# Graph layer on one core: in the first edge phase the senders' rows are regrouped by DMA and turned by VectorE, TensorE turns only the receivers' rows

## The chip, the cores and the metric

One core of one Trainium2 chip runs the whole program, one launch. The number is the device time in microseconds (us) of an execution. Engines are named as the profile names them: PE (TensorE), DVE (VectorE), ACT (ScalarE), POOL (GpSimd), SP (SyncE, which here only issues DMAs).

## The reference

25,000 nodes and 12,500 edges, F = 256 features, float32. For each edge the receiver's row, the sender's row and the edge's own row are laid side by side (768 numbers) and go through two small networks of two layers each:

```python
feat = jnp.concatenate([x[dst], x[src], edge_attr], axis=1)          # 12500 x 768
h = silu(feat @ w_full1.T + b_full1) @ w_full2.T + b_full2
score = sigmoid(batchnorm(h, gamma_int, beta_int))                    # over all edges
m = silu(feat @ w_n1.T + b_n1) @ w_n2.T + b_n2
out = segment_sum(score * m, dst, num_segments=25000)
y = relu(x + batchnorm(out, gamma_bn, beta_bn))                       # over all nodes
return layernorm(x + y)
```

`dst` is sorted, `src` is not. The batch norm of `h` needs every edge before the first score exists, so the edges are gone through twice.

## The kernel before, in words

**Groups and pairs.** The edges are cut into 24 groups of 512 and a tail of 212. Two groups make a pair, an even and an odd one; 12 pairs run one after the other, the tail first. There are three phases: the first edge phase (h for all groups, m's first layer for the even ones; up to about 440 us), the second edge phase (the rest of m, scores, messages, sums and a scatter with addition into a table of nodes; up to about 730 us), and the node phase. The change is in the first.

**Features have to be turned.** A matmul wants the 768 features of a group along the partitions: six chunks k = 0 to 5 of 128 features by 512 edges (`x_hi`, `x_lo`; every float32 value is split into two float32r parts, and a product takes three matmuls). In memory an edge's row lies along one partition. Chunks 0 and 1 are the receiver's row, 2 and 3 the sender's, 4 and 5 the edge's own. The rows of x are fetched by POOL with indirect DMAs, one for 128 rows, into the tile `land`, which has two slots, so that a whole group's eight gathers (four for receivers, four for senders) can land while the group before is still being turned. PE turns chunks 0 to 3 with four 128x128 transposes each (`turn_chunk`, L906); ACT takes the high part out of PSUM (L493), DVE the low part (L668); for odd groups ACT also keeps a whole copy in `x32` (L497), which is stored to `x_dram` for the second phase. The edges' own rows go another way: SP loads them so that every quarter of the partitions (32 of them) holds one quarter of the features (L295), and DVE's transpose in 32x32 blocks (`turn_edges`, L719) writes chunks 4 and 5 straight into `x32`. The weights of these chunks are put in the same order of features by POOL (L439).

**The order on PE in a pair** is written out in `body`. Five stages: A, layer 1 of h for the even group (36 matmuls); B, layer 2 of h for the odd group of the pair before (12); C, layer 1 of m for the even group (36), and after each chunk k < 4 the turning of chunk k of the odd group; D, layer 2 of h for the even group (12); E, layer 1 of h for the odd group (36), with the turning of the next pair's even group in the same way.

**The order on the other queues** is written out too. POOL gathers for a group when PE has turned the last gathered chunk of the group two before it in the slot (`turned`). SP issues per pair, one after the other: two DMAs of zeros into the node table (L312), the edge rows of the next even group, in pairs 1 to 5 three stores of `units` (results kept for the second phase, L349), two stores of `x32` (L356), the edge rows of the next odd group, two rows of indices. DVE does, per pair: the count of equal receivers of earlier groups, `turn_edges` of the odd group, the split of the first layer's result for h (`split_h`), six `rest_chunk`s (the low parts), statistics, `turn_edges` and six `rest_chunk`s of the next even group.

## Time and profile before

| | |
|---|---|
| time, median of 3 runs | 971.36 us (969.65 to 973.38) |
| the profiled execution's own time | 970.78 us, of which 969.0 us are the span from its first to its last instruction |
| PE busy | 884.8 us, 91% |
| DVE busy | 649.3 us, 67% |
| ACT busy | 568.3 us, 59% |
| POOL busy | 411.5 us, 42% |
| mean granted TensorE clock | 0.967 |
| DMA | 220.91 MB, mean 228 GB/s |

The busy shares are averages over the three phases. The row of PE in the 40 slices has nothing but nines in the first edge phase, so the phase has to be read by itself: its chain of waits says what sets its length, and the windows of one pair say how much room the other engines and the DMA engines have.

### The profile page before, as it was taken

How to read it: one execution, taken by the hardware profiler on the slowest of the kernel's cores; microseconds unless marked ns; L12 is line 12 of the kernel's file. 1: busy time of each engine (PE TensorE's matmuls, PEld its weight loads, DVE VectorE, ACT ScalarE, POOL GpSimd, SP SyncE). 2: the span in 40 equal slices, each digit the busy share in tenths (PEclk: the TensorE clock that was granted, in tenths of full speed). 3: DMA queues.
4: the chain of work that ended last, by engine and by line, in shares of the span. 5: the costliest groups of instructions: out<-in, count | busy, mean ns of one | idle time of the engine just before them, and what ended most of it. 6: DMA issues, size and time to landing. Idle time of an engine off the chain costs nothing.

```text
span 969.0 us, 15112 instructions
## 1 busy us (share of the span) xinstructions
PE 884.8 (91%) x4878; PEld 737.7 (76%) x4878; DVE 649.3 (67%) x1704; ACT 568.3 (59%) x1273; POOL 411.5 (42%) x438
## 2 busy tenths in 40 slices
PE   4999999999999999999999999999606889899993
PEld 3888888888888888887888888888606668787772
DVE  3455565665657566568777777767405997888996
ACT  3344445435443543535767766567215995998997
POOL 5754363445436345300566666666560001223222
PEclk9999999999999999999999999999857999999997
DMA  7998898899669669832587888776459984998995
GB/s 167 249 274 233 253 290 261 246 251 305 158 191 293 191 181 245 244 103 77 127 196 179 208 207 190 180 187 112 58 76 348 421 324 157 363 348 308 347 336 236
DMA packets 166054, 220.91 MB, mean 228 GB/s; under 512 B 63717, under 2 KB 128499, under 8 KB 165995
## 3 DMA queue, kind: packets, MB, share of 16 engines
q1 hardware_dynamic: 137128, 157.54, 51.5%
q0 software_dynamic: 23488, 38.42, 20.3%
q10 hardware_dynamic: 5378, 24.29, 6.1%
q8 instruction: 21, 0.34, 0.1%
q14 instruction: 39, 0.31, 0.1%
HBM read 130.43 MB, written 89.78 MB: 227 GB/s over the span
## 4 chain that ended last, share of the span: by engine, by line
PE 57%; DMA 20%; POOL 13%; issue 5%; DVE 2%; ACT 2%; SPq 0%; POOLq 0%; ACTq 0%; DVEq 0%
PE bank L924 32%; POOL node_table L467 12%; DMA node_table<-sums,cur 10%; PE bank L932 8%; PE bank L1283 7%; DMA rest<-node_table 5%; PE bank L906 4%; DMA rest<-in_x 3%; PE bank L1294 2%; PE bank L1256 1%; PE bank L1290 1%; POOL land L428 1%; DMA xr<-in_x 1%; DMA g<-in_src 1%; DMA out_rows<-xr 1%
## 5 line engine op out<-in xcount | busy, mean ns | idle before, releaser
L428 POOL DMA_INDIRECT land<-in_x,cur x196 | 191.2, 976 | 58.9 <-issue 52.1
L467 POOL DMA_INDIRECT node_table<-sums,cur x98 | 160.5, 1637 | 118.8 <-DMA node_table<-sums,cur 60.4
L668 DVE TENSOR_TENSOR x_lo<-bank,x_hi 128x512 fp32r<-128x512 f32 (+1 forms) x102 | 68.1, 669 | 92.4 <-ACT x L497 49.6
L924 PE MATMUL bank<-x_hi,w1h_hi 128*128 128x512 f32 (+1 forms) x300 | 122.1, 407 | 0.7 <-DVE x_lo L668 0.7
L924 PE MATMUL bank<-x_hi,w1m_hi 128*128 128x512 f32 (+1 forms) x300 | 122.4, 408 | 0.0
L493 ACT ACTIVATE x_hi<-bank 128x512 fp32r<-128x512 f32 (+1 forms) x102 | 59.3, 583 | 104.9 <-PE bank L906 104.9
L924 PE MATMUL bank<-x_lo,w1h_hi 128*128 128x512 f32 (+1 forms) x300 | 117.6, 392 | 0.0
L924 PE MATMUL bank<-x_hi,w1h_lo 128*128 128x512 f32 (+1 forms) x300 | 117.4, 391 | 0.0
L924 PE MATMUL bank<-x_hi,w1m_lo 128*128 128x512 f32 (+1 forms) x300 | 116.5, 388 | 0.0
L924 PE MATMUL bank<-x_lo,w1m_hi 128*128 128x512 f32 (+1 forms) x300 | 115.8, 386 | 0.0
L1283 PE MATMUL bank<-work,rest 128*128 128x128 f32 x680 | 86.4, 283 | 7.3 <-DMA rest<-in_x 4.1
L1283 PEld LDWEIGHTS bank<-work,rest 128*128 128x128 f32 x680 | 79.9, 195 | 16.1 <-issue 8.0
L514 ACT ACTIVATE g<-bank,b1c 128x512 f32<-128x512 f32 (+1 forms) x50 | 30.9, 670 | 89.1 <-PE bank L924 89.1
L601 ACT ACTIVATE sums<-bank 128x1024 f32<-128x1024 f32 (+2 forms) x26 | 25.2, 974 | 85.0 <-PE bank L1037 52.1
L1310 POOL TENSOR_SCALAR rest<-rest,row_rstd,row_shift 128x256 f32<-128x256 f32 x63 | 34.5, 557 | 87.5 <-DVE row_shift L1428 87.5
L1037 PE MATMUL bank<-msg_hi,same 128*128 128x256 f32 x243 | 61.6, 291 | 9.6 <-DVE msg_lo L797 8.9
L924 PEld LDWEIGHTS bank<-x_hi,w1h_lo 128*128 128x128 f32 x300 | 56.9, 190 | 13.3
L924 PEld LDWEIGHTS bank<-x_hi,w1h_hi 128*128 128x128 f32 x300 | 57.0, 190 | 12.2 <-DVE x_lo L668 1.1
L1389 DVE SCALAR_TENSOR_TENSOR rest<-bank,rest 128x256 f32<-128x256 f32 x160 | 66.1, 416 | 0.0
L423 POOL COPY cur<-idx 128x8 int32<-128x8 int32 (+1 forms) x25 | 4.7, 188 | 144.2 <-PE bank L906 136.2
L924 PEld LDWEIGHTS bank<-x_hi,w1m_lo 128*128 128x128 f32 x300 | 56.3, 188 | 12.2
L924 PEld LDWEIGHTS bank<-x_lo,w1h_hi 128*128 128x128 f32 x300 | 57.1, 190 | 11.0
(196 smaller groups left out, 2144.8 us busy)
## 6 DMA issues: line engine op xcount, KB each, us to landing
node_table<-zero SPq DMA_DIRECT2D x25, 1024.0 KB, 11.1
rest<-node_table SPq DMA_DIRECT2D x34, 640.0 KB, 11.2
rest<-in_x SPq DMA_DIRECT2D x32, 640.0 KB, 6.9
out_rows<-rest ACTq DMA_DIRECT2D x30, 640.0 KB
x_turned<-x SPq DMA_DIRECT2D x22, 768.0 KB, 4.4
x<-x_turned SPq DMA_DIRECT2D x22, 768.0 KB, 4.3
land<-in_edge_attr SPq DMA_DIRECT2D x96, 128.0 KB, 6.2
drow<-in_dst SPq DMA_DIRECT2D x48, 256.0 KB, 5.8
```

Source lines behind the costliest of these rows:

```text
L428: pool.indirect_dma_start(out=land[0:r, slot, kind, t, :], out_offset=None, in_=x, in_offset=bass.IndirectOffsetOnAxis(ap=cur[0:r, slot, k ...
L467: pool.indirect_dma_start(out=table, out_offset=bass.IndirectOffsetOnAxis(ap=cur2[0:r, g % 2, t:t + 1], axis=0), in_=sums[0:r, g % 2, t, : ...
L493: act.activation(x_hl[0][:, k, 0:n], bank[:, TURN + k % 2, 0:n], ACT.Copy).then_inc(hi_ready, 1)
L514: act.activation(g32[:, c, 0:n], bank[:, first + c, 0:n], ACT.Silu, bias=b1c[:, H, c:c + 1]).then_inc(silu_h, 1)
L668: dve.tensor_tensor(x_hl[1][:, k, 0:n], bank[:, TURN + k % 2, 0:n], x_hl[0][:, k, 0:n].bitcast(F32), ALU.subtract).then_inc(lo_ready, 1)
L906: last = pe.transpose(bank[:, TURN + k % 2, t * P:t * P + r], land[0:r, slot, kind, t, half * P:(half + 1) * P], ident[0:r, 0:r])
L924: last = pe.matmul(bank[:, first + c, 0:n], w[wi][:, k, c * P:(c + 1) * P], x_hl[vi][:, k, 0:n], start=(k == 0 and j == 0), stop=(k == KC ...
L932: last = pe.matmul(bank[:, L2 + c, 0:n], w[wi][:, k, c * P:(c + 1) * P], v[vi][:, k, 0:n], start=(i == 0), stop=(i == 3 * MC - 1))
L1037: last = pe.matmul(edge_banks(FRONT)[0:ra, a, :], same[0:rows[b], odd, same_at[b] + a * P:same_at[b] + a * P + ra], msg_hl[v][0:rows[b], b ...
L1283: pe.matmul(z[0:n, i * P:(i + 1) * P], turned_t[:, i * n:(i + 1) * n], diag[:, h * P:(h + 1) * P], start=(not whole and i * P % 512 == 0), ...
L1310: last = pool.tensor_scalar(y, y, one(row_rstd, q, j), one(row_shift, q, j), ALU.mult, ALU.add)
L1389: dve.scalar_tensor_tensor(out=xs[:, row(j)], in0=z[0:n, row(j)], scalar=0.0, in1=xs[:, row(j)], op0=ALU.max, op1=ALU.add, accum_out=one(r ...
```

## The change

It does five things in the first edge phase.

- `KX`, the number of chunks that PE turns in a full group, goes from 4 to 2: the receivers' alone.
- The senders' rows land in a tile `land_s`. SP waits until the group's four gathers have landed and copies them inside SBUF, with eight DMAs of 64 KB, into a tile `quarters` (`sender_rows`): each quarter of the partitions then holds 128 of the 512 features of sender and edge together. The edge rows are loaded into the other two quarters, with two DMAs of 256 KB in place of four of 128 KB. DVE turns all four chunks from `quarters` into `x32` (`turn_x`), four block transposes a group in place of two.
- `quarters` has two slots, but the gathered rows now have one tile for receivers (`land_d`) and one for senders (`land_s`), without a second slot. POOL gathers a group's senders when the senders of the group before have been copied away (`bounced`), and then its receivers when PE has turned the receivers of the group before. For the very first full group both land in `x32`.
- SP's order has eight copies more after each load of edge rows; the stores of `x32` and `units` stay behind the even group's copies, and the first store of `x32` waits for two chunks of ACT in place of three.
- At the start the weights of chunks 2 to 5 are reordered, half by DVE and half by POOL, and PE starts on the first weight matrix without waiting for the second. The tail's senders are reordered by two copies on DVE and its six chunks are still turned by PE.

```diff
+            quarters = sa("quarters", [P, 2, GE // SQ, F // 2])
-            land = sa("land", [P, 2, 3, TG, F])
+            land = [sa("land_d", [P, TG, F]), sa("land_s", [P, TG, F])]
+        def rows_home(i, kind):
+            if is_first(i, 2) and i == 1:
+                return x32[:, MC * kind:MC * kind + MC, :].rearrange("p k e -> p (k e)").rearrange("p (t f) -> p t f", f=F)
+            return land[kind]
-        KX = 2 * F // P
+        KX = F // P
...
+            def sender_rows(p, odd):
+
+                i = at(p, odd)
+                slot = i % 2
+                sp.wait_ge(land_s_in[slot], 64 * p + 96 if odd else 64 * p + 64)
+                to = quarters[:, slot, :, :].rearrange("p (t b) w -> p t b w", b=P // SQ)
+                for a in range(2):
+                    for b in range(P // SQ):
+                        sp.dma_start(to[a * SQ:(a + 1) * SQ, :, b, :],
+                                     rows_home(i, 1)[b * SQ:(b + 1) * SQ, :, a * P:(a + 1) * P]).then_inc(bounced[slot], 16)
...
+            sender_rows(0, 0)
             sp.wait_ge(turned, KC)
             edge_rows(group(0, 1), 0)
+            sender_rows(0, 1)
...
-                    sp.wait_ge(e_turned, e_turned_to(at(p, 0), KC - 1))
+                    sp.wait_ge(x_turned, x_turned_to(at(p, 0), KC - 1))
                     edge_rows(group(p + 1, 0), 1)
+                    sender_rows(p + 1, 0)
...
-                    sp.wait_ge(e_turned, e_turned_to(at(p, 1), KC - 1))
                     edge_rows(group(p + 1, 1), 0)
+                    sender_rows(p + 1, 1)
...
+def order_weights(eng, b):
+            for c in range(MC):
+                eng.tensor_copy(w1_ord[:, b, c, :].rearrange("p (k a i) -> p k a i", a=P // SQ, i=SQ),
+                                w1_raw[:, b, c, F:3 * F].rearrange("p (a k i) -> p k a i", a=P // SQ, i=SQ)).then_inc(w_ordered[b], 1)
...
             def gather(p, odd):
+                if n == 2:
+                    pool.wait_ge(tail_ordered, len(TAIL))
+                elif n > 2:
+                    pool.wait_ge(bounced[(n - 1) % 2], 128 * (n // 2))
+                if n >= 2:
+                    pool.wait_ge(turned, turned_to(n - 2, 0))
...
+                rows_in(1, land_s_in)
+                if n > 1:
+                    pool.wait_ge(turned, turned_to(n - 1, KX - 1))
+                rows_in(0, land_d_in)
...
-            def turn_edges(p, odd):
+            def turn_x(p, odd):
+                dve.wait_ge(edges_in[slot], 32 * p + 32 + (TAIL_E if odd else 0))
+                dve.wait_ge(bounced[slot], 128 * p + 128)
                 for k in range(KX, KC):
+                    if p > 0:
+
+                        dve.wait_ge(spilled[k // HALF], 16 * p)
+                    if i > 1:
+
+                        dve.wait_ge(lo_ready, KC * (i - 1) + k + 1)
+                    else:
+
+                        dve.wait_ge(turned, KC)
                     dve.transpose(x32[:, k, :].rearrange("p (s j) -> p s j", j=SQ),
+                                  quarters[:, slot, :, (k - KX) * SQ:(k - KX + 1) * SQ]).then_inc(x_turned, 1)
```

SP in a pair with stores of `units`, before (`land` takes the edge rows, `node_table` the zeros, `x_turned` is the store of `x32`):

```order
L312 DMA node_table<-zero 2048x1x128 x2
L295 DMA land<-in_edge_attr 32x16x64 [waits e_turned]
L295 DMA land<-in_edge_attr 32x16x64 x3
L349 DMA unit_dram<-units 128x1024 [waits silu_m,taken_h]
L349 DMA unit_dram<-units 128x1024 x2
L356 DMA x_turned<-x 128x1536 [waits x32_ready]
L356 DMA x_turned<-x 128x1536 [waits e_turned,x32_ready]
```

and the same place in the changed kernel:

```order
L332 DMA node_table<-zero 2048x1x128 x2
L305 DMA quarters<-in_edge_attr 32x16x128 [waits x_turned]
L305 DMA quarters<-in_edge_attr 32x16x128
L323 DMA quarters<-land_s 32x4x128 [waits land_s_in1]
L323 DMA quarters<-land_s 32x4x128 x7
L372 DMA unit_dram<-units 128x1024 [waits silu_m,taken_h]
L372 DMA unit_dram<-units 128x1024 x2
L378 DMA x_turned<-x 128x1536 [waits x_turned,x32_ready]
L378 DMA x_turned<-x 128x1536 [waits x_turned]
```

The eight copies out of `land_s`, and the wait for the gathers that they hold, now stand between the zeros and the stores.

POOL for one group in the first edge phase, before:

```order
L423 COPY cur<-idx 128x8 [waits turned]
L428 DMA land<-in_x,cur 128x256 [waits cur_ready]
L428 DMA land<-in_x,cur 128x256 x7
```

and in the changed kernel (`land_s` first, then `land_d`):

```order
L457 COPY cur<-idx 128x8 [waits turned,bounced0]
L462 DMA land_s<-in_x,cur 128x256 [waits cur_ready]
L462 DMA land_s<-in_x,cur 128x256 x3
L462 DMA land_d<-in_x,cur 128x256 [waits turned]
L462 DMA land_d<-in_x,cur 128x256 x3
```

One wait for a group became two: the senders hang on SP's copies, the receivers on PE's turning of the group just before.

DVE at the start, from the tail's low parts to the first full group's, before:

```order
L668 TENSOR_TENSOR x_lo<-bank,x_hi 128x212 [waits hi_ready] x6
L719 STREAM_TRANSPOSE x<-land 128x512 [waits land_e1]
L719 STREAM_TRANSPOSE x<-land 128x512
L678 CAST g_hi<-g 128x212 [waits silu_h] x2
L681 TENSOR_TENSOR g_lo<-g,g_hi 128x212 [waits ghi_ready] x2
L668 TENSOR_TENSOR x_lo<-bank,x_hi 128x512 [waits hi_ready] x4
```

and in the changed kernel:

```order
L708 TENSOR_TENSOR x_lo<-bank,x_hi 128x212 [waits hi_ready] x6
L761 STREAM_TRANSPOSE x<-quarters 128x512 [waits turned,bounced1,edges_in1]
L761 STREAM_TRANSPOSE x<-quarters 128x512 [waits turned] x3
L718 CAST g_hi<-g 128x212 [waits silu_h] x2
L721 TENSOR_TENSOR g_lo<-g,g_hi 128x212 [waits ghi_ready] x2
L708 TENSOR_TENSOR x_lo<-bank,x_hi 128x512 [waits hi_ready] x2
```

All low parts of the first full group now stand behind transposes that wait for its senders' copies.

## Rows read from the trace of the kernel before

**Rows 1.** Chain of waits, two pairs: start us, us, engine and line

```profile
99.13 11.20 PE bank L924 x48
...
269.66 11.20 PE bank L924 x48
280.86 2.75 PE bank L932 x12
283.61 1.38 PE bank L924 x6
284.99 0.44 PE bank L906 x4
...
290.92 2.77 PE bank L924 x12
293.69 2.75 PE bank L932 x12
```

**Rows 2.** Chain of waits, the step into the second edge phase

```profile
474.38 2.40 PE bank L1037 x20
478.56 1.56 POOL node_table L467
```

**Rows 3.** Windows of two pairs: length, busy us by engine, clock, DMA share, GB/s

```profile
99.10:133.20 34.10, 34.10 (x166) 27.89 (x165) 20.71 (x44) 15.48 (x26) 16.01 (x18) 1.00 0.89 256
269.60:303.70 34.10, 34.10 (x166) 27.90 (x165) 20.71 (x44) 15.48 (x26) 16.01 (x18) 1.00 0.77 214
```

**Rows 4.** Timeline of POOL, start and one pair

```profile
17.47 0.99 POOL L428 DMA_INDIRECT land<-in_x,cur  x1 [0.27 <-POOL cur L423]
21.27 0.94 POOL L428 DMA_INDIRECT land<-in_x,cur  x1 [0.31 <-issue]
120.92 0.97 POOL L428 DMA_INDIRECT land<-in_x,cur  x1 [0.27 <-POOL cur L423]
129.70 0.95 POOL L428 DMA_INDIRECT land<-in_x,cur  x1 [0.30 <-issue]
```

**Rows 5.** Chain of waits, the start

```profile
26.27 3.53 DMA land<-in_x,cur
29.80 0.05 issue
...
33.80 9.73 PE bank L924 x48
```

**Rows 6.** Timeline of SP, start and two pairs

```profile
21.00 1.43 SPq L308 DMA_DIRECT2D drow<-in_dst  x3
26.79 1.93 SPq L295 DMA_DIRECT2D land<-in_edge_attr  x4
92.52 6.05 SPq L312 DMA_DIRECT2D node_table<-zero  x2
98.62 7.77 SPq L295 DMA_DIRECT2D land<-in_edge_attr  x4
113.83 1.65 SPq L349 DMA_DIRECT2D unit_dram<-units  x3
119.76 2.15 SPq L356 DMA_DIRECT2D x_turned<-x  x2
```

**Rows 7.** Timeline of DVE, start and one pair

```profile
29.70 0.66 DVE L681 TENSOR_TENSOR g_lo<-g,g_hi 128x212 fp32r<-128x212 f32 x2
331.31 1.29 DVE L688 BATCH_NORM_STATS2 h_stats<-units 128x6 f32<-128x512 f32 x2 [0.91 <-ACT units L535]
332.51 1.29 DVE L719 STREAM_TRANSPOSE x<-land 128x512 f32<-128x512 f32 x2
```

**Rows 8.** DMA queues, 100 to 104 us: packets, MB, share of 16 engines

```profile
q1 hardware_dynamic: 2626, 1.34, 111.1%
q0 software_dynamic: 21, 0.02, 1.5%
```

**Rows 9.** DMA queues, 106 to 110 us

```profile
q0 software_dynamic: 163, 0.47, 60.7%
q1 hardware_dynamic: 1492, 0.38, 58.0%
```

**Rows 10.** DMA queues, 122 to 126 us

```profile
q1 hardware_dynamic: 708, 1.11, 77.8%
q0 software_dynamic: 63, 0.19, 24.4%
```

**Rows 11.** DMA issues of the page: count, KB each, median us to landing

```profile
x_turned<-x SPq DMA_DIRECT2D x22, 768.0 KB, 4.4
land<-in_edge_attr SPq DMA_DIRECT2D x96, 128.0 KB, 6.2
unit_dram<-units SPq DMA_DIRECT2D x15, 512.0 KB, 3.6
```

More of the change, by code:

```diff
@@ L445, in edges_pool @@
                                base=0, pattern=[[-1, P]], channel_multiplier=1).then_inc(c_mask, 1)
-            for p in range(-1, NP - 1):
-                if p >= 0:
-                    pool.wait_ge(turned, turned_to(at(p, 0), KX - 1))
-                    gather(p + 1, 0)
-                pool.wait_ge(turned, turned_to(at(p, 1), KX - 1))
-                gather(p + 1, 1)
+            gather(0, 1)
+            for p in range(1, NP):
+                gather(p, 0)
+                gather(p, 1)
             pool.wait_ge(idx_step, 5)
@@ L734, in edges_dve @@
                 count_earlier(p - 1, 1)
-                turn_edges(p, 1)
+                turn_x(p, 1)
                 split_h(p, 0)
@@ L890, in edges_pe, with turn_chunk @@
                     if layer == 1 and k >= KX:
[L891 to L892 removed]
+                        pe.wait_ge(w_ordered[b], c + 1)
+                        part = w1_ord[:, b, c, (k - KX) * P:(k - KX + 1) * P]
                     last = pe.transpose(bank[:, TURN + u % 4, c * P:(c + 1) * P], part, ident[:, :])
                 last.then_inc(w_turned, 1)
[L896 removed]
+            def turn_chunk(i, rows, slot, rows_in, k):
@@ L897, in turn_chunk @@
                 if k == 0:
-                    pe.wait_ge(land_x[slot], rows_in)
-                if k == KX:
-                    pe.wait_ge(land_e[slot], edges_in)
-                if not (is_first(i, 1) and k < 2):
-                    pe.wait_ge(lo_ready, KC * i + k - 1)
-                kind, half = divmod(k, F // P)
-                for t, r in enumerate(rows):
-                    last = pe.transpose(bank[:, TURN + k % 2, t * P:t * P + r],
-                                        land[0:r, slot, kind, t, half * P:(half + 1) * P], ident[0:r, 0:r])
+                    pe.wait_ge(land_d_in[slot], rows_in)
@@ new lines, in turn_chunk @@
+                if is_first(i, 1):
+                    if k == KX:
+                        pe.wait_ge(tail_ordered, len(TAIL))
+                        pe.wait_ge(edges_in[0], TAIL_E)
+                    if k >= 2:
+                        pe.wait_ge(lo_ready, k - 1)
+                elif is_first(i, 2):
+                    pe.wait_ge(lo_ready, KC - 1 + k)
+                else:
+                    pe.wait_ge(lo_ready, KC * (i - 1) + k + 1)
+                for t, r in enumerate(rows):
+                    if k < KX:
+                        part = rows_home(i, 0)[0:r, t, k * P:(k + 1) * P]
+                    else:
+                        part = tail_ord[0:r, t, k - KX, :, :].rearrange("p a i -> p (a i)")
+                    last = pe.transpose(bank[:, TURN + k % 2, t * P:t * P + r], part, ident[0:r, 0:r])
```

103 lines of the change are left out of this document (50 added, 53 removed).

## The prediction, made before the changed kernel had run

> **What bounds the kernel now.** I read the chain of waits first. Through the first edge phase it names PE alone: in each pair the matmuls of stages E and A in one run of 11.20 us, B with 2.75, then C with 1.38 to 1.40 for six matmuls and 0.44 for four transposes in turn [rows 1]. The windows say the same: PE is busy for all of the 34.10 us of a pair, at full granted clock, while DVE has 20.71, ACT 15.48, POOL 16.01 [rows 3]. So in this phase a microsecond taken off PE is a microsecond of the program, as long as nothing else becomes late. The step into the second phase hangs on PE as well: the scatter that begins at 478.56, from where POOL leads the chain, is preceded by PE's sums of 474.38 [rows 2]. What the first phase gives, the end therefore gets; nothing that the change adds runs in the second or third phase. The one resource near its limit is the DMA engines: their share is 0.89 in a pair with stores of `units`, 0.77 in one without [rows 3].
>
> **What goes from PE.** 24 groups lose two turned chunks each, 48 chunks of 0.44 us [rows 1]. Two of them belong to the first full group and lie in the start, where PE waits for gathered rows anyway; 46 x 0.44 = 20.2 us count. A pair shrinks from 34.10 to 34.10 - 4 x 0.44 = 32.34 us.
>
> **What the other engines get.** DVE turns two more chunks a group. Two took 1.29 us [rows 7], so a pair's four more are 2.6: 20.71 + 2.6 = 23.3 of 32.34 us. ACT loses the copies of chunks 2 and 3 of odd groups. Low parts that came out of PSUM now come out of SBUF, at the same size; I cost that at nothing. All this lies beside PE. Gathers on POOL stay 16 a pair.
>
> **The start.** The first full group's senders are gathered first: their four DMAs start from 17.47 to 21.27 [rows 4], and the last gather of the eight took 3.53 us from its start to landing [rows 5]; so senders are there at 21.27 + 3.5 = 24.8. SP is free by then (its indices end at 22.4). Eight copies: the lower bound of an issue is 1.93 / 4 = 0.48 us, that is 3.9 in all [rows 6]; landing some 3 us behind the last start, 24.8 + 3.4 + 3 = 31.2. Then DVE: four transposes 2.6, the tail's split 1.3 (two copies and two subtractions, of which the latter are 0.66 [rows 7]), one low part 0.7: 35.8. Before, the run of 48 matmuls in 9.73 us that holds the first stage A starts at 33.80, twelve of them being the tail's last short ones, so A started near 35.0. The start costs 0.8; PE stands still for about 1.5 us just ahead, and a slower issue (1.5 us a copy instead of 0.48) would add 8. I take +1.2, range 0 to 6. The waits on the first weight matrix bring nothing, since PE is later held by the gathers until 29.80 anyway [rows 5].
>
> **The steady state.** I put time 0 at the start of A. In the new pair B starts at 8.4, C at 11.2, D at 20.4, E at 23.1. Each gathered tile has one slot now, so there are two chances to be late.
>
> (a) The even group's receivers. PE turns the last receiver chunk of the odd group at 11.2 + 1.38 + 0.44 + 1.40 + 0.44 = 14.9. POOL starts its four gathers at 15.1 and, at one in 1.25 us ((129.70 - 120.92) / 7, [rows 4]), the last at 18.9. With 3.5 us to landing they are there at 22.4. PE wants them behind the first chunk of E, at 23.1 + 1.4 = 24.5: 2.1 us to spare, where before there was a whole stage. The odd group's receivers are asked for at about 26.8 and wanted at 32.3 + 12.6 = 44.9, with plenty to spare.
>
> What moves beside (a) decides. Before, the stores of `units` went out 11.9 us after A began (113.83 [rows 6] against 99.13 + 12 x 0.233 = 101.93, since the first 12 of the 48 matmuls still are stage E [rows 1]), the stores of `x32` at 17.8 (119.76 [rows 6]). Now both stand behind the even group's sender copies. Zeros take 6.05 us of SP's issue [rows 6] and about 6 of the queue (1.34 MB in 4 us, [rows 8]), and while they ran the gathers moved 0.02 MB in 4 us: they stand nearly still [rows 8]. Next to the stores of `x32` and the beginning of edge rows the gathers moved 0.19 MB in 4 us [rows 10], next to edge rows 0.47 [rows 9], of the 0.5 MB that four gathers hold. So I follow: zeros from about 1 to 8; senders of the even group landed at about 10; copies issued to 14.5; then in pairs 1 to 5 stores of `units` at 14.5 to 16 and of `x32` at 16 to 18.5, together 3 MB, which at 0.4 MB a us last till about 23. The receivers' gathers fall right into these: till 23 they get 0.25 to 0.3 MB (0.05 a us beside stores, more before), the rest takes 2 us more, landing about 25.5 against 24.5. I take 1 us late in each of five pairs: +5 us, bounds 0 and 5 x 3 = 15. In the pairs without stores of `units` 1.5 MB end near 20.5 and the gathers still land by about 23.5: nothing.
>
> (b) The round trip. Senders of a group are gathered only when those before are copied: 3.8 us from first to last start, 3.5 to landing, 8 x 0.48 = 3.9 of copies, 3 to landing: 14.2 us a group, 28.4 a pair, under 32.34. It is not on PE's path as long as that holds. DVE's `turn_x` of the odd group (about 5) and of the even group (behind the statistics, near 25.4, [rows 7]) find the copies landed at about 2 and 17. The latter also waits for both stores of `x32`, landed by about 24 to 26; a low part would then be out at 29 against a need at 32.3. That is 3 us of cover.
>
> The DMA engines carry 8 x 128 more pieces of 512 bytes a group and 2048 pieces of 256 bytes become 1024 of 512. Zeros (512 bytes) went at 2626 packets in 4 us, 656 a us, alone [rows 8], so the added 1024 cost 1.6 us of the queue a group and the halved count of edge pieces gives about as much back. The share of 0.89 x 34.10 = 30.3 us stays about 30 in a pair of 32.34.
>
> **Sum.** 970.8 (profiled execution) - 20.2 + 1.2 + 5 = 956.8. The median of the runs lies 0.6 above that execution: 957.4, I say 957.
>
> **Rivals.**
>
> 1. Nothing is late in the steady state. For it: 0.47 MB in 4 us beside the edge rows, with both queues near 60% [rows 9]; if stores leave the gathers as much, receivers land at 22.4 to 23. Against it: rows 8 and 10. Result 970.8 - 20.2 + 1.2 + 0.6 = 952.4.
> The Trainium skill, page "DMA: Bandwidth & Descriptors", section "Queues, rings and completion order", says that each engine goes round robin between its queues, one packet at a time; by that gathers would not be starved and this rival would be the result. Rows 8 show 21 packets against 2626, which speaks against an even turn here.
>
> 2. Slower than before: the round trip of the one slot sets the pair. Its place is (b). If a copy's landing takes what an edge DMA of 128 KB takes, 6.2 us [rows 11], the round is 3.8 + 3.5 + 3.9 + 6.2 = 17.4 us, 34.8 a pair against 32.34: +2.5 in each of 10 to 11 pairs, 952.4 + 26 = 978; with copies issued at the 7.77 / 4 = 1.9 us of an edge DMA behind zeros [rows 6] it is far more. It decides from a round of 16.2 us on. For it: gathers issued under zeros gain nothing for 4 us or more. Against it: the copies of 64 KB are issued into a queue that has just been drained, and stores of 512 KB landed in 3.6 us.
> The same page, section "Rules for kernel authors", warns that transfers under 64 KB are mostly overhead and should be made large; the sixteen copies a pair are at that size, which weighs for this rival, and no row here has such a copy.
>
> 3. No difference: (a) is late by about 1.5 us in all 11 pairs, since the copies themselves hold up the gathers too: 952.4 + 16 = 969.
>
> 4. DVE, in order, stands in `turn_x` until `x32` is stored in the pairs with `units`, and PE gets low parts 1 to 2 us late on top of (a): 962 to 966.
>
> **How the numbers follow.** Forecast 0.40 (own range 953.5 to 961), rival 1 0.20, rival 4 0.12, rival 3 0.14, rival 2 0.14. Faster by over 0.5%, about what a measurement here can tell from no change, is below 966.5: forecast, rivals 1 and 4, 0.72. Within 0.5%: rival 3, 0.14. Slower: rival 2, 0.14. The range reaches from rival 1 with a start that costs less, and some stalled PE time less than thought, 949, to between rivals 3 and 2, 973; it leaves out most of rival 2 and little below.
>
> **What would show it.** In the profile after: 16 transposes a pair on PE and pairs of 32.3 us where nothing is late; in pairs 1 to 5 PE idle about 1 us in front of a transpose of `land_d` in stage E, released by the gathers; none, or under 0.5 us, in pairs 6 to 10; the first A near 36; POOL waiting for `bounced` without PE waiting behind. Wrong would be it if PE idled in front of layer 1 for DVE, if pairs were alike with and without stores of `units`, or if a sender copy took over 5 us to land.

## The result: slower, and the profile after

The changed kernel takes 993.52 us (median of 4 runs, 991.54 to 1001.43) against 972.37 us of the kernel before beside it (969.65 to 976.0): ratio 1.0217, interval 1.0176 to 1.0257. 957 us was forecast, so the sign is wrong. The profiled execution took 995.34 us, span 993.6. In one kernel of the experiments, the one without zeros and stores of `units`, two of ten runs (991.78 and 996.21 us) were in a slower state of the chip and its time leaves them out.

| | after | how it stands to before |
|---|---|---|
| PE busy | 877.3 us | 7.5 less, though 20 were taken off |
| DVE busy | 676.9 us | 27.6 more |
| POOL, ACT busy | 411.2 and 558.9 us | 0.3 less, and 9.4 less |
| mean granted TensorE clock | 0.954 | was 0.967 |
| DMA | 233.51 MB, mean 235 GB/s | 12.6 MB more |

The chain of waits, by engine and by what was worked on:

```profile
DMA 39%; PE 19%; POOL 19%; issue 9%; SPq 9%; ACT 2%; DVE 2%; POOLq 0%; ACTq 0%; DVEq 0%
DMA land_s<-in_x,cur 13%; POOL node_table L505 11%; DMA node_table<-sums,cur 10%; SPq L323 9%; PE bank L1339 6%; POOL land_s L462 6%; PE bank L980 6%; DMA quarters<-land_s 5%; DMA rest<-in_x 5%; DMA rest<-node_table 3%; PE bank L988 2%; PE bank L1350 2%; ACT work L1527 1%; DMA x_turned<-x 1%; PE bank L1346 1%
```

Four entries that did not lead before are one loop: gathers of senders issued (POOL `land_s`), landing (DMA `land_s`), eight copies issued (SPq L323), landing (DMA `quarters`). In order of time, where [rows 1] had nothing but PE (start us, us, what):

```profile
98.75 0.20 POOL cur L457
...
102.98 8.36 DMA land_s<-in_x,cur
111.34 0.02 issue
111.36 0.59 SPq L323
...
115.85 3.71 DMA quarters<-land_s
119.56 0.06 issue
119.61 0.20 POOL cur L457
...
123.84 6.55 DMA land_s<-in_x,cur
...
135.01 3.21 DMA quarters<-land_s
138.22 0.06 issue
138.28 0.20 POOL cur L457
```

One round, from one `cur` to the next, is 20.9 us, the next 18.7: 39.5 for two groups, and a pair has two groups. The windows of that pair and of its pieces, then of one without stores of `units` (columns as in [rows 3]):

```profile
99.20:138.30 39.10, 34.35 (x147) 27.24 (x146) 23.10 (x48) 14.56 (x24) 15.79 (x18) 0.91 0.94 248
105.00:109.00 4.00, 0.00 (x0) 0.00 (x0) 2.12 (x4) 1.94 (x4) 3.01 (x4) 0.75 1.04 225
109.00:112.00 3.00, 2.59 (x6) 2.11 (x7) 3.00 (x6) 1.66 (x3) 0.00 (x0) 0.50 1.04 251
112.00:115.00 3.00, 3.00 (x11) 2.30 (x11) 3.00 (x12) 0.00 (x0) 0.00 (x0) 0.70 0.44 89
115.00:118.00 3.00, 3.00 (x14) 2.43 (x13) 3.00 (x10) 0.00 (x0) 0.00 (x0) 1.00 0.49 107
270.00:305.20 35.20, 35.20 (x162) 28.67 (x161) 25.40 (x57) 14.65 (x24) 16.48 (x18) 1.00 0.91 241
```

PE is idle for 4.75 us of the 39.10, and what it does in 34.35 takes 32.3 at full clock: after the idle stretch the granted clock is 0.50, the lower level of 1.2 GHz, and a 512-column matmul starts every 0.43 us in place of 0.233. A stall of 4.5 us costs another 2.

What PE and DVE wait for between 50 and 470 us (us in total, times, longest):

```profile
PE bank L980 <- DVE x_lo L708: 25.2, 8, 6.5
PE bank L963 <- DMA land_d<-in_x,cur: 3.0, 4, 1.2
DVE x L761 <- DMA x_turned<-x: 70.5, 22, 7.8
```

So the loop reaches PE through two more links. SP issues the stores of `x32` behind the even group's copies, DVE's transposes wait for these stores, and the low parts (`x_lo`) stand behind the transposes.

The time from the first matmul of stage C to that of the next pair, for the eleven such pairs, shows where the first phase went (read from PE's timeline of each kernel):

| kernel | pairs, us | first C / last C at |
|---|---|---|
| before | 34.1 each | 44.7 / 419.9 |
| after | 33.5 40.3 40.3 37.3 35.8 40.7 32.3 32.9 33.7 33.9 34.1 | 48.9 / 443.6 |

In these two traces the start lost 4.2 us and the pairs 19.6, together 23.8; the spans differ by 24.6. Against the forecast (first C at 45.9, eleven pairs of 32.34 and 5 us late, 360.7) the start missed by 3.0 and the pairs by 34.0, of 38.5 in all.

### The profile page after: what moved, and what is told of

It is laid out like the page before. It is cut to its first block, busy times and chain, and to the rows that moved or that the text cites. A ratio compares the mean times of both kernels' runs of the same rounds, so it can differ in the third digit from the quotient of the medians.

```text
span 993.6 us, 14980 instructions
## 1 busy us (share of the span) xinstructions
PE 877.3 (88%) x4686; PEld 725.0 (73%) x4686; DVE 676.9 (68%) x1756; ACT 558.9 (56%) x1251; POOL 411.2 (41%) x436
## 2 busy tenths in 40 slices
DMA packets 168359, 233.51 MB, mean 235 GB/s; under 512 B 16868, under 2 KB 130802, under 8 KB 168298
## 4 chain that ended last, share of the span: by engine, by line
DMA 39%; PE 19%; POOL 19%; issue 9%; SPq 9%; ACT 2%; DVE 2%; POOLq 0%; ACTq 0%; DVEq 0%
DMA land_s<-in_x,cur 13%; POOL node_table L505 11%; DMA node_table<-sums,cur 10%; SPq L323 9%; PE bank L1339 6%; POOL land_s L462 6%; PE bank L980 6%; DMA quarters<-land_s 5%; DMA rest<-in_x 5%; DMA rest<-node_table 3%; PE bank L988 2%; PE bank L1350 2%; ACT work L1527 1%; DMA x_turned<-x 1%; PE bank L1346 1%
## 5 line engine op out<-in xcount | busy, mean ns | idle before, releaser
L980 PE MATMUL bank<-x_hi,w1h_hi 128*128 128x512 f32 (+1 forms) x300 | 125.4, 418 | 30.5 <-DVE x_lo L708 30.3
L980 PE MATMUL bank<-x_lo,w1h_hi 128*128 128x512 f32 (+1 forms) x300 | 121.1, 404 | 0.0
L980 PE MATMUL bank<-x_hi,w1h_lo 128*128 128x512 f32 (+1 forms) x300 | 120.8, 403 | 0.0
L980 PE MATMUL bank<-x_hi,w1m_hi 128*128 128x512 f32 (+1 forms) x300 | 120.1, 400 | 0.0
L761 DVE STREAM_TRANSPOSE x<-quarters 128x512 f32<-128x512 f32 x96 | 61.1, 686 | 81.5 <-DMA x_turned<-x 70.5
L462 POOL DMA_INDIRECT land_d<-in_x,cur x94 | 91.1, 969 | 51.7 <-PE bank L963 26.5
L528 ACT ACTIVATE x_hi<-x 128x512 fp32r<-128x512 f32 x96 | 59.9, 631 | 87.3 <-DVE x L761 51.8
L462 POOL DMA_INDIRECT land_s<-in_x,cur x94 | 91.3, 972 | 27.9 <-issue 21.6
L702 DVE TENSOR_TENSOR x_lo<-x,x_hi 128x512 fp32r<-128x512 f32 x96 | 63.4, 691 | 26.4 <-ACT x_hi L528 25.0
L639 ACT ACTIVATE sums<-bank 128x1024 f32<-128x1024 f32 (+2 forms) x26 | 25.2, 974 | 82.7 <-PE bank L1093 49.9
L980 PEld LDWEIGHTS bank<-x_lo,w1h_hi 128*128 128x128 f32 x300 | 59.6, 199 | 12.3
```

What stands on the lines that cost most here:

```text
L462: pool.indirect_dma_start(out=rows_home(n, kind)[0:r, t, :], out_offset=None, in_=x, in_offset=bass.IndirectOffsetOnAxis(ap=cur[0:r, slot, ...
L528: act.activation(x_hl[0][:, k, :], x32[:, k, :], ACT.Copy).then_inc(hi_ready, 1)
L639: last = act.activation(sums[0:r, g % 2, ts, :], edge_banks(FRONT)[0:r, ts, :], ACT.Copy)
L702: dve.tensor_tensor(x_hl[1][:, k, :], x32[:, k, :], x_hl[0][:, k, :].bitcast(F32), ALU.subtract).then_inc(lo_ready, 1)
L761: dve.transpose(x32[:, k, :].rearrange("p (s j) -> p s j", j=SQ), quarters[:, slot, :, (k - KX) * SQ:(k - KX + 1) * SQ]).then_inc(x_turned, 1)
L980: last = pe.matmul(bank[:, first + c, 0:n], w[wi][:, k, c * P:(c + 1) * P], x_hl[vi][:, k, 0:n], start=(k == 0 and j == 0), stop=(k == KC ...
```

## The experiments

The expectations speak of theories. A: the senders' round trip is slow since its gathers are starved by zeros and stores. B: the stores of `x32` stand behind the even group's copies in SP's order, and DVE, in order, waits for them. C: the copies themselves are too long. D: the receivers' gathers, with one slot, are late.

**What PE gained.** The kernel before, with one of four transposes left in chunks 2 and 3 (nothing else changed; three quarters of their edges are not turned).

```diff
-                for t, r in enumerate(rows):
+                for t, r in enumerate(rows[0:1] if k >= 2 and len(rows) == TG else rows):
```

> The kernel before, with only one of the four transposes of PE in chunks 2 and 3 of the full groups; three quarters of the senders' turned features are left out. It measures the term PE by itself, with no copies and no new waits. If 0.44 us a chunk is right, 46 x 0.33 = 15.2 us go, the pairs fall from 34.1 to 32.8 us and the kernel to about 0.984 of the kernel before. If a transpose is partly hidden, the gain is under 10 us.

Measured 961.55 us, ratio 0.9863 (0.9815 to 0.9912). All pairs take 32.8 us: 1.3 less for 12 transposes, 0.11 each, as [rows 1] said. The term of 0.44 us a chunk stands. The ratio expected was 0.984, inside the interval.

**The order of SP.** Four kernels move transfers and keep all of them: zeros of the pairs 0 to 5 put off to the last pair and behind it; the even group's copies behind the stores; the stores of `x32` ahead of those of `units`; the stores of `units` behind the odd group's senders' landing.

```diff
-                zeros(2 * p)
-                zeros(2 * p + 1)
+                more_zeros(0 if p <= OUT else 2 if p < NP - 1 else 8)
```

> The changed kernel, but the zeros of the node table, two DMAs of 1 MB a pair, are taken out of pairs 0 to 5 and issued at the end of the first edge phase. Theory A (the senders' gathers stand still while zeros and stores fill the queue, so the round gather - copies - next gather takes 19 us a group and PE waits 3 to 6.5 us in each of pairs 1 to 5): half of the starvation is gone, pairs 1 to 5 fall from 37.3 to 39.7 us to about 34 or 35, the kernel to about 975. Theory B (the stores of x32 stand behind the even group's copies in SP's order and DVE, in order, waits for them): zeros only push the copies a little, pairs 1 to 5 lose 1 us, the kernel stays near 988. Theory C (the eight copies themselves, 5.1 us of issue and 2 to 4 of landing, are what is too long): no change beyond 2 us.

```diff
                     edge_rows(group(p + 1, 0), 1)
-                    sender_rows(p + 1, 0)
                 if 0 < p <= OUT:
...
+                    sender_rows(p + 1, 0)
                     edge_rows(group(p + 1, 1), 0)
```

> The changed kernel, but SP issues the even group's eight copies behind the stores of units and of x32 instead of ahead of them. Theory B: DVE no longer waits 7 us for the stores of x32, PE's waits in pairs 1 to 5 go, about 975. Theory A: the stores go out earlier but now the copies are what comes late, bounced comes 5 to 8 us later, the next gathers with it, and the kernel is as slow or slower, 990 to 1010. Theory C: like A, no gain.

```diff
                     sender_rows(p + 1, 0)
+                if p < NP - 1:
+                    sp.wait_ge(x32_ready, KX * p + KX)
+                    for half in range(2):
...
                 if 0 < p <= OUT:
```

> The changed kernel, but SP issues the two stores of x32 ahead of the three stores of units, both still behind the even group's copies. Theory B (DVE, in order, waits for the stores of x32, and that wait is what PE sees): these stores land 4 us earlier in pairs 1 to 5, PE's waits of 3 to 6.5 us go nearly, about 975. Theory A (the round gather, landing, eight copies, next gather sets the pair at 2 x 19 us in pairs 1 to 5, and DVE's wait is only where it shows): the round has the same transfers in it, PE waits elsewhere, C to C stays 36 to 40 us in pairs 1 to 5, the kernel within 5 us of the changed one.

```diff
                     edge_rows(group(p + 1, 1), 0)
+                    sp.wait_ge(land_s_in[0], 64 * (p + 1) + 96)
+                    if 0 < p <= OUT:
...
                     sender_rows(p + 1, 1)
```

> The changed kernel with SP's copies; only the three stores of units of pairs 1 to 5 are moved: SP issues them when the odd group's senders have landed, just ahead of that group's eight copies, whose 5 us of issue then cover them. Theory A: the odd group's senders land in 4 to 5.5 us instead of about 8.4, the copies start 1.8 us later, so each of pairs 1 to 5 gains 1 to 2 us, and the stores of x32 land sooner: 980 to 987. Theory B: DVE's wait for x32 goes as in e6, PE waits for land_d instead, about 990. Theory C: unchanged, 993.

| order | us | ratio | interval |
|---|---|---|---|
| zeros late | 993.06 | 1.0187 | 1.0115 to 1.026 |
| stores first | 1015.61 | 1.0421 | 1.035 to 1.0492 |
| `x32` first | 996.25 | 1.0255 | 1.0202 to 1.0308 |
| `units` behind | 992.28 | 1.0181 | 1.0135 to 1.0226 |

No order brings the kernel back. Theory A had 975 us for the late zeros and 980 to 987 for `units` behind, and both came out at the changed kernel's time; B had about 975 for the second and the third. The wait changes its name: in the changed kernel PE waits for `x_lo`, with the stores of `x32` first for `land_d`. From the waits of that kernel (us in total, times, longest):

```profile
PE bank L964 <- DMA land_d<-in_x,cur: 23.6, 8, 4.4
```

PE's waits for `x_lo` are down to 4.6 us there, and the time is the same. That speaks against B as the cause. It also shows the receivers' single slot right behind: with `units` behind, PE waits 19.9 us for `land_d`, with all the stores first 37.0, where the changed kernel has 3.0. So theory A alone does not account for these four; D takes over where A's wait is eased. With the zeros late the first phase is 14.5 us shorter than in the changed kernel (last C at 429.1) and all of it is given back: nine zeros then go out from 424.78 to 453.7, and two waits that end on them or on the loads behind them are these (between 440 and 490 us):

```profile
POOL cur L505 <- DMA node_table<-zero: 68.5, 1, 68.5
ACT x_hi L609 <- DMA x<-x_turned: 11.8, 1, 11.8
```

**Less to move.** The stores of `units`, and their loads in the second phase, cut to 32 of 1024 columns (results are lost); that and the zeros late; half of the sender copies left out from pair 1 on (half of the senders' features are stale).

```diff
-                        sp.dma_start(unit_dram[p - 1, q], units[:, home_first(p - 1), q, :, :]
-                                     .rearrange("p c e -> p (c e)")).then_inc(stored, 16)
+                        sp.dma_start(unit_dram[p - 1, q][:, 0:32], units[:, home_first(p - 1), q, 0, 0:32]).then_inc(stored, 16)
```

> The changed kernel, but of the three stores of units a pair in pairs 1 to 5 (512 KB each) only 16 KB are stored and later loaded; the rest of these results is left out. Theory A: 1.5 MB less stand before the odd group's senders, whose gathers land in 4 to 5 us instead of 8.4, pairs 1 to 5 fall to 34 or 35 us, about 975. Theory B: the stores of x32 land about 4 us earlier, PE's waits of 3 to 6.5 us nearly go as well, about 975; so this run does not part A from B but says whether the stores of units are what sets pairs 1 to 5 apart from 6 to 10 (33.7 us). Theory C: pairs 1 to 5 still over 37 us.

> The changed kernel with the zeros of pairs 0 to 5 moved to the end of the phase (as in e1) and the stores of units cut to 16 KB (as in e3, so most of these results are left out). Its first edge phase is what tells; the late zeros cost some 15 us behind it, as in e1. Theory A: with both kinds of large transfers gone the gathers of senders land in 3.5 to 5 us, the round is 14 to 15 us and C to C is 32.3 to 33 us in pairs 1 to 5. Theory C (the copies are too long by themselves): C to C stays over 34 us.

```diff
-                for a in range(2):
+                for a in range(2 if p == 0 else 1):
```

> The changed kernel, but from pair 1 on only four of the eight copies of senders' rows in a group are made; half of the senders' features are left out. Theory C: each round is 2.6 us shorter, a pair 5.2, so pairs 1 to 5 gain all of PE's waits: about 972. Theory A: the gathers still land after 8 us, each pair gains only 2 us or so, about 983. Theory B: the stores of x32 are issued 2.6 us earlier, 2.6 a pair in five pairs, about 980.

973.56 us (0.9999, interval 0.9968 to 1.0031), 976.7 (1.0033, 0.9999 to 1.0066) and 979.04 (1.0047, 1.0008 to 1.0086). Taking away any of the traffic helps by 14 to 20 us, so this does not tell stores from copies. (In the first, 18.4 of the 20 are gained by the last C, at 425.2.) Theory A had 32.3 to 33 us for the pairs 1 to 5 of the second, and it comes near: the pairs 0 to 5 take 32.3 to 34.3 us; PE is busy for nearly all of their time, and the DMA engines have room (late zeros take the gain back later, PE idle for 7.41 us at 456.56):

```profile
50.00:240.00 190.00, 187.15 (x856) 151.44 (x855) 129.58 (x271) 85.10 (x140) 91.48 (x103) 1.00 0.77 191
```

**ACT copies in place of SP.** Eight activations with Copy do what eight DMAs did. In the first kernel SP's order is kept, in the second zeros and `units` go behind the odd group's senders, and ACT's second half of the even copies stands behind `silu_of_m`.

```diff
+                        act.activation(to[a * SQ:(a + 1) * SQ, :, b, :],
+                                       rows_home(i, 1)[b * SQ:(b + 1) * SQ, :, a * P:(a + 1) * P], ACT.Copy).then_inc(bounced[slot], 1)
```

> The changed kernel, but the senders' rows are moved into quarters by ACT, with eight copies of 32 partitions x 512 a group, instead of by SP's eight DMAs; ACT makes those of the odd group at the start of stage A and those of the next even group behind chunk 1 in stage C. All results are the full ones. Theory A: the copies take 8 x 0.63 = 5 us and no landing, no 1 MB a pair of DMA, and the round is 3.8 + 4 to 8 + 5 = 13 to 17 us; the stores of x32 no longer stand behind the copies. Pairs fall to 32.3 to 34 us and the kernel to 953 to 965, faster than the kernel before. Theory C: the same, since it takes the DMA copies away. Theory D (the gathers of receivers with one slot are the limit): pairs with stores of units stay 1 to 2 us above 32.3 with PE waiting for land_d, about 965. If ACT becomes late instead, PE waits for high parts and the kernel is over 972.

> ACT makes the copies, as in e8, with two repairs. ACT makes four of the next even group's eight copies behind chunk 1 and four only behind the first layer of m, so that PE's wait of 1.54 us a pair for that layer's result goes. And SP issues the stores of x32 and the edge rows first and the stores of units and the zeros only once the next odd group's senders have landed, where of the gathers only the odd group's receivers, with 10 us to spare, are still on their way. Theory A (large transfers that meet a gather with one slot are what costs): PE's waits for land_d of 0.9 to 2.4 us go too, pairs fall from 35.3 to 32.4 to 33.5 us, the kernel to 952 to 962, faster than the kernel before. Theory D (a receivers' gather asked for at 14.9 and wanted at 24.5 is too late whatever runs beside it): pairs stay at 33.5 to 34.5, the kernel at 965 to 975.

989.69 us (1.0166, 1.0124 to 1.0208) and 999.8 (1.0246, 1.0209 to 1.0282); theory A had 953 to 965 and 952 to 962. No copy is a DMA any more, the pairs are even (35.1 to 35.9 us with one of 38.3, and 35.1 to 37.3), and still slow. From the waits of PE, the first kernel's two and the second's one:

```profile
PE bank L983 <- ACT units L548: 16.9, 11, 1.5
PE bank L966 <- DMA land_d<-in_x,cur: 13.7, 11, 2.4
```

```profile
PE bank L969 <- DMA land_d<-in_x,cur: 30.0, 11, 3.2
```

PE no longer waits for `x_lo` in either. In the first, ACT with its copies is a wait of its own, 1.5 us a pair; the rest, and all of it in the second, are the receivers' gathers. So the copies by DMA are not the whole cause (C), but these two do not try the senders' round either: they show what the receivers' single slot can cost. In the second, POOL can ask for the even group's receivers only when PE has turned the odd group's and they land while stores of `x32` and edge rows move. First and last of the four on POOL's timeline, then PE's (start us, us, what; in brackets the idle time ahead and what ended it):

```profile
307.78 0.94 POOL L448 DMA_INDIRECT land_d<-in_x,cur  x1 [2.91 <-PE bank L969]
...
311.53 0.94 POOL L448 DMA_INDIRECT land_d<-in_x,cur  x1 [0.30 <-issue]
```

```profile
319.71 0.65 PE L969 MATMUL bank<-ident,land_d 128*128 128x128 f32 x4 [2.58 <-DMA land_d<-in_x,cur]
```

From the last issue to PE's start it is 8.2 us. What all these kernels share is a gather that takes 6 to 8 us, with half a pair to do it in.

**Two landing slots.** The memory is dealt out the other way: two slots each for `land_d` and `land_s`, one for `quarters`; the receivers' and senders' gathers wait for the group two before. Edge rows of the even group then wait for DVE's turning of the odd one, those of the odd group go behind the indices. The first kernel keeps SP's copies, the second gives them to ACT.

```diff
-            land = [sa("land_d", [P, TG, F]), sa("land_s", [P, TG, F])]
-            quarters = sa("quarters", [P, 2, GE // SQ, F // 2])
+            land = [sa("land_d", [P, 2, TG, F]), sa("land_s", [P, 2, TG, F])]
+            quarters = sa("quarters", [P, 1, GE // SQ, F // 2])
...
-                    pool.wait_ge(bounced[(n - 1) % 2], 128 * (n // 2))
+                    pool.wait_ge(bounced[slot], 128 * ((n - 1) // 2))
...
-                if n > 1:
-                    pool.wait_ge(turned, turned_to(n - 1, KX - 1))
```

> The same slots as in the run with ACT's copies (two for receivers, two for senders, one for quarters), but the copies are still SP's eight DMAs. SP: zeros, edge rows and copies of the next even group, units, x32, indices, edge rows and copies of the next odd group. Everything is computed. It takes the single slot away and leaves the copies' way. Theory A/D (the single landing slots turn every slow gather into idle time of PE): most of the 20 us of loss goes, pairs of 32.3 to 34, 957 to 972 us. Theory C (eight copies by DMA, 5.1 us of issue and 2 to 4 of landing, now held in one slot of quarters, are what is late): 985 or more, PE waiting for x_lo behind DVE, DVE behind quarters<-land_s. Theory B (x32 stores behind the even copies): DVE waits for x_turned<-x, PE idle on x_lo of 1 to 4 us in pairs 1 to 5, 970 to 985.

> Against the changed kernel: the memory is dealt out the other way round. The gathered rows get two slots for receivers and two for senders again, quarters keeps one. ACT makes the eight copies (from SBUF to SBUF, before its high parts), so SP has none to issue, and a group's gathers wait only for the group two before it. SP issues zeros first, then the edge rows of the next even group, units, x32, indices, the edge rows of the next odd group. Everything is computed. Theory D/A (what is late is late because each landing tile has one slot and so half a pair in which to be fetched beside 3 to 4.5 MB of other transfers): gathers now have a whole pair of room, no idle time of PE on land_d, pairs of 32.3 to 33 us except where ACT's copies or high parts are late, 952 to 962 us, faster than the kernel before by 1 to 2%. Theory C (the transfers and copies are too much for the pair in any order): pairs stay at 34 or more with PE waiting for x_lo in front of layer 1, 968 or more. Rival: ACT is the new wait, since its copies stand ahead of silu_m: 1 to 2 us a pair on ACT, 965 to 980.

With SP's copies 965.99 us (12 runs, 0.9918, 0.9891 to 0.9945), with ACT's 955.42 us (7 runs, 0.9802, 0.9769 to 0.9834). Both came out where theory A had them (957 to 972, and 952 to 962), and the second beats the changed kernel and the one before. Its pairs are 32.3 us, all eleven, which is the 32.34 of the forecast; the chain and two windows, one with and one without stores of `units`:

```profile
111.46 2.75 PE bank L988 x12
114.21 1.38 PE bank L980 x6
115.60 0.44 PE bank L963 x4
```

```profile
98.00:130.30 32.30, 32.30 (x150) 26.33 (x149) 22.53 (x49) 24.15 (x41) 16.30 (x18) 1.00 0.91 277
259.50:291.80 32.30, 32.30 (x149) 26.34 (x148) 22.54 (x49) 24.15 (x41) 16.29 (x18) 1.00 0.78 228
```

PE is the chain again, at full clock. ACT's copies cost 0.63 us each, 9.6 a pair more busy time than in the changed kernel, all beside PE. And the gathers are no faster than there; from its DMA issues of 60 to 400 us (count, median us to landing):

```profile
land_d<-in_x,cur POOLq DMA_INDIRECT x84, 5.1
land_s<-in_x,cur POOLq DMA_INDIRECT x80, 6.1
```

The changed kernel has 4.1 and 6.4 in the same window. What differs is the time that they may take, since POOL asks for a group when the group two before it has left its slot.

With SP's copies nine of the eleven pairs take 32.3 to 32.5 us and two 36.1. There B is seen: a store of `x32` lands after 9.18 us and DVE stands in front of its transpose, PE in front of `x_lo`. The chain around the first of the two, and the timeline of DVE:

```profile
125.93 9.18 DMA x_turned<-x
...
135.77 1.27 DVE x L758 x2
```

```profile
132.90 0.71 DVE L758 STREAM_TRANSPOSE x<-quarters 128x512 f32<-128x512 f32 x1 [4.48 <-DMA x_turned<-x]
```

**Which of the slots.** That kernel with the single slot put back as a wait on POOL: for the senders, for the receivers, for both. SP's order and the one slot of `quarters` stay.

```diff
-                    pool.wait_ge(bounced[slot], 128 * ((n - 1) // 2))
+                    pool.wait_ge(bounced[(n - 1) % 2], 128 * (n // 2))
```

> The kernel with two landing slots and SP's copies, with one wait on POOL put back: the senders of a group are gathered only when the senders of the group before have been copied away, as with one slot. Everything is computed. Theory A (the round trip of the senders, gather 6.5 to 8.4 us to land, 5.1 of issue, 2 to 4 of landing, is what sets the slow pairs): most of the loss comes back, 983 to 995 us, PE waits for x_lo in front of layer 1, 3 to 5 us a pair. Theory D (the receivers' slot is the cause): stays at 964 to 972.

```diff
                 rows_in(1, land_s_in)
+                if n > 1:
+                    pool.wait_ge(turned, turned_to(n - 1, KX - 1))
                 rows_in(0, land_d_in)
```

> The same kernel with the other wait put back instead: the receivers of a group are gathered only when PE has turned those of the group before. Everything is computed. Since POOL works in order, the next senders stand behind this wait too. Theory A: little, 966 to 975 us. Theory D: PE waits 2 to 5 us a pair for land_d in stage E, 980 to 995. By the sum of the prediction, part (a): 5 us, in the pairs with stores of units alone.

> Both waits put back, with SP's order and the one slot of quarters kept. Everything is computed. If the two single slots explain the changed kernel, the time is at 985 to 997 us, as the changed kernel's 993; if SP's order (edge rows of the odd group behind the stores and the indices, copies of the even group only after turn_x of the odd one) had a part in it, it differs by more than 5 us from that: below 985, the order of the changed kernel had a part in the loss.

| single slot for | us | ratio | interval | last C at |
|---|---|---|---|---|
| none | 965.99 | 0.9918 | 0.9891 to 0.9945 | 412.9 |
| receivers | 972.2 | 0.9976 | 0.9947 to 1.0005 | 420.8 |
| senders | 1000.76 | 1.0286 | 1.0248 to 1.0324 | 450.2 |
| both | 1001.1 | 1.0287 | 1.0253 to 1.032 | 451.1 |

In this order of SP the senders' slot alone costs 35 us, the receivers' alone 6, and beside the senders' nothing more. Expected were 983 to 995 for the senders, 966 to 975 for the receivers and 985 to 997 for both; the two kernels with the senders' wait are slower than that. From the waits of the kernel with one senders' slot, between 50 and 470 us:

```profile
POOL cur L456 <- DMA quarters<-land_s: 168.5, 21, 10.0
DVE x L758 <- DMA x_turned<-x: 75.0, 22, 8.7
PE bank L977 <- DVE x_lo L705: 31.8, 10, 6.8
```

and the receivers' case, a typical pair of its second half (timeline of PE):

```profile
300.49 0.65 PE L962 MATMUL bank<-ident,land_d 128*128 128x128 f32 x4 [1.26 <-DMA land_d<-in_x,cur]
```

The last kernel has the changed kernel's two waits and takes 7.6 us more than its 993.52. SP's order and the one slot of `quarters` differ together there; which of them it is was not tried. With one slot of `quarters` the copies also wait for DVE, so the 35 us are the price of the senders' slot in this kernel; the changed kernel with nothing but a second senders' slot was not run.

## Why the prediction was wrong, step by step

- **20.2 us off PE: right.** 0.44 us a chunk, and pairs of 32.3 us where nothing is late.
- **Lateness (b), the senders' round trip: the step that failed.** It put 3.8 of issue, 3.5 to landing, 3.9 of copies and 3 to landing, 14.2 us, and 2 us to spare. In the pair shown it was 4.2, then 8.36 and 6.55 to landing, 4.5 to the last copy's start, 3.71 and 3.21 to its landing: 20.9 and 18.7. Three of four terms were near; the one that was mis-sized is the gather's landing, 3.5 us in the sum against 8.36 and 6.55. It was taken from the start of the program, 3.53 us [rows 5], where the other queue was less full: from 26 to 30 us of the kernel before it is this.

```profile
q1 hardware_dynamic: 1411, 0.35, 40.4%
```

The paragraph on (a) had read from [rows 8] that gathers hardly move under zeros, and (b) did not use it. The copies were issued at 0.64 us, not at the lower bound of 0.48. Rival 2 named this mechanism, with its threshold of 16.2 us, had the wrong term grow (the copies' landing) and was given 0.14. Its time, 978, was low: it had the pairs 26 us too long and they were 39.0, of which 10.8 is the clock. One of the prediction's own signs of being wrong came: PE idle in front of layer 1 for DVE, 25.2 of its 28.2 us.
- **Lateness (a), the receivers: near in size, in part by luck, and hidden in the result.** Forecast +5 us, alone +6 (972.2 against 965.99). In the two traces the pairs are 11.3 us longer (374.5 against 363.2) and the start 3.3 us shorter, so the 6 is less than what the slot does to the pairs; and in the second kernel with ACT's copies it kept PE idle for 30.0 us. In the changed kernel, where the senders are late, it shows as 3.0 us. That it comes in pairs with `units` alone was wrong: with one receivers' slot PE waits for `land_d` for 1.0 to 1.6 us in each of the last five pairs, which store none.
- **DMA engines carry no more: wrong.** From 50 to 400 us SP's queue used 80.0% of 16 engines with SP's copies and 63.7% with ACT's: 57 us for 172 copies, 0.33 a copy, 5.3 a pair, where the forecast had 3.2. The halved count of edge pieces gave nothing back on that queue: before 60.2% of pairs of 34.1, 20.5 us a pair, with ACT's copies 63.7% of 32.3, 20.6. The gathers' queue, q0, went from 8.0 us a pair to 6.3 for the same gathers, though, so the two queues together did lose 1.6, where the forecast had 3.2 from the edge pieces. Whether it is theirs was not tried. The rows from 50 to 400 us (packets, MB, share of 16 engines), of before, of ACT's copies and of SP's, in that order:

```profile
q1 hardware_dynamic: 92785, 62.14, 60.2%
q0 software_dynamic: 7787, 21.29, 23.3%
```

```profile
q1 hardware_dynamic: 76192, 65.07, 63.7%
q0 software_dynamic: 8156, 22.28, 19.5%
```

```profile
q1 hardware_dynamic: 98156, 74.96, 80.0%
```

- **The start: +1.2 forecast, +4.2 between the two traces at the first C.** Senders landed at 24.8 as worked out. The eight copies took 6.20 us of issue, not 3.9, DVE began at 33.32, and stage A at 37.51 in place of 35.8. Then the clock, which no term had: from SP's timeline, DVE's and the windows of the changed kernel,

```profile
24.81 6.20 SPq L323 DMA_DIRECT2D quarters<-x  x8
```

```profile
33.32 2.49 DVE L761 STREAM_TRANSPOSE x<-quarters 128x512 f32<-128x512 f32 x4 [5.55 <-DMA quarters<-x]
```

```profile
37.50:41.00 3.50, 3.49 (x11) 2.78 (x12) 3.50 (x9) 0.00 (x0) 0.41 (x1) 0.67 0.51 134
```

  How much of the 4.2 belongs to the change stays open, since a start differs between executions by about as much. The kernel with a quarter of the transposes begins as the kernel before does, and in its trace the first C is at 48.28, not 44.7, behind this wait for gathered rows:

```profile
31.52 1.11 PE L906 MATMUL bank<-ident,land 128*128 128x128 f32 x4 [4.29 <-DMA land<-in_x,cur]
```

  The kernel with half of the copies begins as the changed one does, and there it is at 45.54, not 48.86.

- **The clock after a stall: a missing term.** PE's idle stretches between the first C and the last sum to 28.2 us, and the pairs are 39.0 longer than eleven of 32.34. The other 10.8 are matmuls at a lower granted clock behind the five stalls of over 3 us, some 2 us each.
- **Rival 4 (DVE in `turn_x` behind the stores of `x32`)** is the link through which PE feels the delay in the changed kernel (DVE waits 70.5 us for `x_turned<-x`), but not its cause: with two landing slots and the same sort of order DVE waits 24.3 us and PE in two pairs only.
- **Rival 1**, in which nothing is late because the gathers take their turn between other transfers, did not come. From 120 to 123 us, with three gathers begun since 120.07, the one queue that moved anything was SP's, with zeros and edge rows:

```profile
q1 hardware_dynamic: 1536, 0.90, 102.9%
```

  The gathers' packets appear between 124 and 125 us, 3.9 us or more behind the first issue. Not all of this is their neighbours' doing: at the start of the kernel before, a gather issued at 10.63 had its first packets between 12 and 13 us, 1.4 to 2.4 us later. The prediction's reading of [rows 8] needs the same correction, as the first of the gathers that stood still there had been issued at 99.66. Once they move, they do not get an even turn either; this is from 126 to 127 us, with gathers outstanding:

```profile
q1 hardware_dynamic: 524, 0.27, 88.5%
q0 software_dynamic: 32, 0.09, 23.4%
```

The Trainium skill ("DMA: Bandwidth & Descriptors", section "Queues, rings and completion order") lets each engine go round between its queues packet by packet. The traces of this kernel do not bear that out for gathers beside megabytes of the other queue, and here the measurement decides; whether the gathers' pieces were late to reach the queue or late to be served, no trace here tells.

The same page's advice to make transfers large (section "Rules for kernel authors"), since small ones are mostly overhead, is borne out at the 64 KB of a copy: in the changed kernel a copy took 2.1 us in the median from issue to landing, and in the comparison above it held the queue for 0.33 us.

## What to carry to other kernels

When a tile loses its second slot, its whole chain (release, issue, landing, consumer) must fit into one use of it; take each landing time from a row in the steady state with all neighbours moving, never from the start of the program. Slots belong where latency is longest and most variable (indirect gathers from memory), not at a short hop inside SBUF: here the same bytes of SBUF, dealt out the other way, turned a loss of 2% into a gain of 1% (with SP's order changed to suit), and an engine with room for the copies made it 2%. And price each stall of PE at its length and the slow matmuls behind it.

## What the runs showed of the hardware

- ACT copies 32 partitions by 512 floats into another quarter of the partitions in 0.63 us; SP's DMA for the same needs 0.64 us of issue and 2.1 to 3.7 to land.
- The landing of a gather of 128 rows of 1 KB went from 3.5 us at the start to medians of 4.1 to 6.4 in the phase and 8.8 at most in the chain of waits:

```profile
180.38 8.80 DMA land_s<-in_x,cur
```

- After an idle stretch of 4.45 us PE's matmuls started every 0.43 us, ten of them, before they came back to 0.233.
- Halving the number of the edge rows' pieces, from 256 to 512 bytes, did not lower the time of SP's queue (20.5 and 20.6 us a pair); the gathers' queue beside it went from 8.0 to 6.3.
